# Conditioning joined to the block of the first layers and attention, its pieces spread over the first slots

**Profiler page.** One profiled execution on the slowest core, in us unless ns is written; L12 is line 12 of the kernel. 1 busy time (PEld: TensorE's weight loads), 2 busy tenths in 40 slices (PEclk: granted clock), 3 DMA queues, 4 the chain that ended last, 5 costly groups with the idle time before them and its releaser, 6 DMA issues. The chain is left out here.

```text
span 878.7 us, 21523 instructions
## 1 busy us (share of the span) xinstructions
PE 781.7 (89%) x7349; PEld 675.4 (77%) x7349; DVE 669.7 (76%) x2216; ACT 582.0 (66%) x1249; POOL 634.1 (72%) x532
## 2 busy tenths in 40 slices
PE   3669779877996999999999999999994999999996
PEld 1557668656775788878888787878773999999996
DVE  4366998999879999979999898989884455555541
ACT  2036565555545888879888798888882676766661
POOL 1033666777857999999999999999961355566563
PEclk9579999898997999999999999999996999999999
DMA  7840111110012656555565565655500000000000
GB/s 274 258 136 24 38 39 47 46 30 25 13 61 83 186 184 208 181 174 163 180 207 170 186 194 163 197 162 194 190 17 1 1 24 24 24 24 24 24 25 25
DMA packets 90009, 92.85 MB, mean 106 GB/s; under 512 B 7532, under 2 KB 85268, under 8 KB 89780
## 3 DMA queue, kind: packets, MB, share of 16 engines
q1 hardware_dynamic: 87860, 87.36, 31.3%
q10 hardware_dynamic: 1728, 3.15, 1.2%
q0 software_dynamic: 320, 1.05, 0.4%
HBM read 87.32 MB, written 4.23 MB: 104 GB/s over the span
## 5 line engine op out<-in xcount | busy, mean ns | idle before, releaser
L1401 POOL TENSOR_TENSOR b_bias<-b_bias,b_mask_sum 128x1024 f32<-128x1024 f32 (+1 forms) x134 | 304.7, 2313 | 1.3
L1202 ACT ACTIVATE b_prob<-b_prob,b_lowest 128x256 f32<-128x256 f32 x512 | 227.6, 503 | 19.9 <-DVE b_lowest L1299 18.8
L1299 DVE CUSTOM_DVE_ANT_0 b_prob<-ps,b_bias 128x256 f32<-128x256 f32 x512 | 193.4, 419 | 23.5 <-PE ps L1096 16.1
L1111 PE MATMUL ps<-ident,b_prob 128*128 128x128 f32 x1024 | 141.6, 279 | 7.6 <-ACT b_prob L1202 4.4
L1111 PEld LDWEIGHTS ps<-ident,b_prob 128*128 128x128 f32 x1024 | 114.3, 143 | 22.8 <-issue 11.7
L1309 DVE COPY b_pT<-ps 128x512 f32<-128x512 f32 x128 | 87.4, 683 | 1.2 <-PE ps L1111 0.9
L1211 ACT ACTIVATE b_pT<-ps 128x512 f32<-128x512 f32 x128 | 75.6, 590 | 16.3 <-PE ps L1111 16.2
L822 POOL TENSOR_TENSOR a_st<-a_st,halves 128x1 f32<-128x1 f32 x32 | 24.5, 766 | 72.6 <-DVE a_st L765 72.6
L418 PE MATMUL ps<-c_h_part,w_ff 128*128 128x256 f32 x256 | 74.2, 290 | 0.8 <-DVE c_h_part L1585 0.8
L420 PE MATMUL ps<-c_h_part,w_ff 128*128 128x256 f32 x256 | 73.4, 287 | 0.0
L419 PE MATMUL ps<-c_h_part,w_ff 128*128 128x256 f32 x256 | 73.2, 286 | 0.0
(11 more groups left out here) (197 smaller groups left out, 2122.1 us busy)
## 6 DMA issues: line engine op xcount, KB each, us to landing
b_bias<-in_fside_Bx16xSxS SPq DMA_DIRECT2D x64, 1024.0 KB, 5.3
x_lane<-in_x SPq DMA_DIRECT2D x16, 256.0 KB, 2.8
out<-c_rot SPq DMA_DIRECT2D x16, 256.0 KB, 2.1
a_ada<-ada_scratch ACTq DMA_DIRECT2D x12, 256.0 KB, 3.2
b_ff_raw<-in_ff SPq DMA_DIRECT2D x8, 256.0 KB, 5.2
rows<-in_rows SPq DMA_DIRECT2D x1, 1152.0 KB, 12.2
p_w<-in_L_cond_W SPq DMA_DIRECT2D x1, 1024.0 KB, 9.7
w_sr_w<-in_sr_w SPq DMA_DIRECT2D x2, 512.0 KB, 7.8
```

The costliest lines, as they stand in the source:

```text
L1111: last = pe.transpose(ps[:, T_BANK + x % 2, j * P:(j + 1) * P], prob[:, x % NP_, j * P:(j + 1) * P], t["ident"][:, :])
L1202: act.activation(prob[:, r, j * S:(j + 1) * S], prob[:, r, j * S:(j + 1) * S], ACT.Exp, bias=lowest[:, r, j:j + 1], scale=-1.0).then_inc(e ...
L1299: dve.tensor_tensor_reduce(prob[:, r, j * S:(j + 1) * S], ps[:, S_BANK + e, j * S:(j + 1) * S], bias[y % BURSTS][:, 2 * e + j, :], -1.0, 3 ...
L1401: done = pool.tensor_tensor(part, part, mask_sum[b % LANES][:, c:c + 1, :].to_broadcast([P, n, S]), ALU.add)
```

**Starting point.**

| what | before |
|---|---|
| median of three runs | 879.37 us (878.45 to 880.22) |
| the profiled execution, its span | 880.48 us, 878.7 us |
| busy: TensorE, VectorE, GpSimd, ScalarE | 781.7, 669.7, 634.1, 582.0 us |
| granted TensorE clock 10 to 20, 20 to 30, 30 to 40 us | 1.00, 0.79, 0.50 |
| vector steps of the angles, each | 0.17 to 0.28 us |
| sine of all angles; table load of ScalarE | 0.30 us; 1.28 us |
| hidden product; its silu; add behind the second product | 1.86; 0.77; 0.66 us |
| load of the second weight (1024 KB), issue to landing | 9.7 us |
| four scale and shift copies, each | 0.22 or 0.23 us |

**Reference program.**

```python
# noise time -> scale, shift (first layer)
emb = 5000.0 * t[:, None] * freqs[None, :]                 # 16 x 64
h = concat([sin(emb), cos(emb)], axis=1)                   # 16 x 128
h = silu(h @ W1 + b1)                                      # 16 x 512
h = h @ W2 + b2                                            # 16 x 512
scale, shift = h @ Wsc + bsc, h @ Wsh + bsh                # 16 x 256 each
out = silu(scale * layer_norm(x, gamma, beta) + shift)     # norm over both axes
out = out @ W_in + b_in
out = silu(scale * layer_norm(out, gamma, beta) + shift)
x1 = out @ W_out + b_out + x
# chosen layer, per sequence by itok_B_0_2; then a norm per token
x2 = layer_norm_tokens(x1 + chosen_mlp(x1)) * gamma1 + beta1
# step -> ada rows (used behind the second norm), sixteen-head attention with a
# bias of 16 x 256 x 256 per sequence, feed-forward, rotation by theta and phi
e = (step / 100 * 4000)[:, None] * freqs2[None, :]         # 16 x 128
ada = silu(concat([sin(e), cos(e)], axis=1)) @ W_ada + b_ada
```

**Change tried.** The conditioning is no longer a block: it hands one function per engine to the block of the first layers, and each of its pieces runs at a tick given in `START_AT`. Its scratch lies in the region that attention opens later, so the first attention loads wait for `cleared`. The one semaphore for eight small loads becomes one per use, every first-layer weight has its own, and the loads are issued in another order. The noise angles are made apart from the step and rotation angles. The remainders of the attention weights are taken by GpSimd, not VectorE, and all four weights have their own stage tiles. The four small products share one bank.

```diff
         lanes_at = nc.sbuf_base
-        with nc.cleanup_on_exit():
-            conditioning(nc, a, t, ps, ada, second, first)
         sb("lane_regions", [P, LANES_A * LANE // 4])
...
-            first_and_attention(nc, a, t, ps, ada, lanes, places, open_place)
+            first_and_attention(nc, a, t, ps, ada, lanes, places, open_place, Place(nc, once_at - OPEN, OPEN))
...
+    def early(sp):
+        def load(dst, src, done):
+            sp.dma_start(dst, src).then_inc(done, 16)
+        def tiled(name):
+            return a[name].rearrange("(k p) n -> p k n", p=P)
+        load(tb[:, :], a["condB_t"].partition_broadcast(P), noise_in)
+        load(consts[:, :], a["consts"], noise_in)
+        load(t["ident"][:, :], a["ident"], ident_in)
+        load_x(sp, a, t, 0, 0)
+        load(w1[:, 0, :], a["L0_cond_W1"], w_in["w1"])
+        load(vec_rows[:, :], a["vec_rows"], vecs_in)
+        load(w2[:, :, :], tiled("L0_cond_W2"), w_in["w2"])
+        for i, name in enumerate(("L0_cond_gamma", "L0_cond_beta")):
+            load(gb[:, i, :, :], a[name].rearrange("(c p) d -> p c d", p=P), gb_in)
+        load(wsc[:, :, :], tiled("L0_cond_Wsc"), w_in["wsc"])
+        load(wsh[:, :, :], tiled("L0_cond_Wsh"), w_in["wsh"])
+        load(w["W_in"][:, :, :], tiled("W_in"), whole_in["W_in"])
+        load_x(sp, a, t, 1, 1)
+        load(ti[:, :], a["itok_B_34_63"].partition_broadcast(P), angles_in)
+        load(arg[:, 3 * B:4 * B], a["condB_theta"].partition_broadcast(P), angles_in)
+        load(arg[:, 4 * B:5 * B], a["condB_phi"].partition_broadcast(P), angles_in)
+        load(t["cond"][:, :], a["itok_B_0_2"].rearrange("(o b) -> o b", o=1), cond_in)
+        load(t["rows"][:, :, :], a["rows"].partition_broadcast(P), rows_in)
+        load(w["W_out"][:, :, :], tiled("W_out"), whole_in["W_out"])
+        for l in range(2, LANES_A):
+            load_x(sp, a, t, l, l)
+        for n, _k, _m in first:
+            if n not in ("W_in", "W_out"):
+                load(w[n][:, :, :], tiled(n), whole_in[n])
+        load(bada[:, :], a["L2_cond_b_ada"].partition_broadcast(B), bada_in)
+        load(wada[:, :, :], tiled("L2_cond_W_ada"), w_in["wada"])
+        for i, (n, _k, _m) in enumerate(second):
+            load(stage[i][:, :, :], tiled(n), stage_in[i])
+    def sync(sp):
+        sp.wait_ge(ada_done, 2)
+        sp.dma_start(ada, ada_rows[:, :]).then_inc(ada_out, 16)
+        sp.wait_ge(ada_out, 16)
+    def cleared(sp):
+        for done, n in ((sc_done, 2 * DC), (lo_done, len(second)), (gbT_done, 2), (rot_done, 8)):
+            sp.wait_ge(done, n)
...
+        def low(i):
+            name = second[i][0]
+            raw = stage[i][:, :, :]
+            pool.wait_ge(hi_done, i + 1)
+            if factor(name) != 1.0:
+                pool.tensor_scalar(raw, raw, factor(name), 0.0, ALU.mult, ALU.add).then_inc(scaled, 1)
+                pool.wait_ge(scaled, 1)
+            pool.tensor_tensor(w[name][:, 1, :, :], raw, w[name][:, 0, :, :].bitcast(F32), ALU.subtract).then_inc(lo_done, 1)
...
+        def sin_noise():
             act.wait_ge(args_done, 1)
-            act.activation(trig[:, :], red[:, :], ACT.Sin).then_inc(sin_done, 1)
-            act.wait_ge(sin_done, 1)
-            act.activation(silu2[:, :, :], trig[:, B:3 * B].rearrange("p (c b) -> p c b", c=2),
-                           ACT.Silu).then_inc(silu2_done, 1)
+            act.activation(trig[:, 0:B], red[:, 0:B], ACT.Sin).then_inc(sin_done, 1)
...
+        def sin_rest():
+            act.wait_ge(args_done, 2)
+            act.activation(trig[:, B:], red[:, B:], ACT.Sin).then_inc(sin_done, 1)
+        def silu_step():
+            act.wait_ge(sin_done, 2)
+            act.activation(silu2[:, :, :], trig[:, B:3 * B].rearrange("p (c b) -> p c b", c=2),
+                           ACT.Silu).then_inc(silu2_done, 1)
...
+        def reduced(sin_part):
+            lo, hi = sin_part[0][0], sin_part[-1][1]
+            for p0, p1, turns, _angle in sin_part:
+                then(dve.tensor_scalar(turn[:, p0:p1], arg[:, p0:p1], 1.0 / TWO_PI, turns, ALU.mult, ALU.add))
+            then(dve.tensor_scalar(turn[:, lo:hi], turn[:, lo:hi], ROUND, None, ALU.add))
+            then(dve.tensor_scalar(turn[:, lo:hi], turn[:, lo:hi], -ROUND, None, ALU.add))
+            then(dve.scalar_tensor_tensor(red[:, lo:hi], turn[:, lo:hi], -PI_A, arg[:, lo:hi], ALU.mult, ALU.add))
+            then(dve.scalar_tensor_tensor(red[:, lo:hi], turn[:, lo:hi], -PI_B, red[:, lo:hi], ALU.mult, ALU.add))
+            then(dve.scalar_tensor_tensor(red[:, lo:hi], turn[:, lo:hi], -PI_C, red[:, lo:hi], ALU.mult, ALU.add))
+            for p0, p1, _turns, angle in sin_part:
+                then(dve.tensor_scalar(red[:, p0:p1], red[:, p0:p1], angle, SIN_EDGE, ALU.add, ALU.min))
+            dve.tensor_scalar(red[:, lo:hi], red[:, lo:hi], -SIN_EDGE, None, ALU.max).then_inc(args_done, 1)
+        def noise_args():
+            dve.wait_ge(noise_in, 32)
             then(dve.tensor_scalar(arg[:, 0:B], tb[:, :], 5000.0, consts[:, 0:1], ALU.mult, ALU.mult))
+            reduced(((0, B, consts[:, 2:3], consts[:, 3:4]),))
+        def step_args():
+            dve.wait_ge(angles_in, 48)
...
+        def rest_args():
+            reduced(((B, 2 * B, 0.0, 0.0), (2 * B, 3 * B, 0.25, np.pi / 2),
+                     (3 * B, 5 * B, 0.0, 0.0), (5 * B, 7 * B, 0.25, np.pi / 2)))
...
+START_AT = {
+    "fill": 0, "low": (195, 210, 225, 240),
+    "sin_noise": 0, "hidden": 20, "sin_rest": 82, "silu_step": 83, "high": (185, 200, 215, 230),
+    "noise_args": 0, "vectors": 9, "query_bias": 10, "gains": 33, "hidden2": 36, "scales": 48, "step_args": 50,
+    "rest_args": 64, "ada_rows": 150, "rotations": 110,
+    "turn_vectors": 5, "turn_gains": 15, "hidden_mm": 13, "hidden2_mm": 21, "scales_mm": 40, "ada_mm": 130,
+}
...
-def by_route(eng, cond, b, body, neither=None):
+def by_route(eng, ready, cond, b, body, neither=None):
+    eng.wait_ge(ready, 16)
...
+            start.early(sp)
+            start.sync(sp)
             one.early(sp)
+            one.sync(sp, range(1, 2))
+            start.cleared(sp)
             two.early(sp)
-            one.sync(sp)
+            one.sync(sp, range(2, B // LANES_A))
             two.sync(sp)
...
+            begin, stages, pieces = start.tensor(pe), one.tensor(pe), two.tensor(pe)
             for k in ticks:
+                begin(k)
                 pieces(k - ATTENTION_AT)
                 stages(k)
...
+                if b == 0:
+                    pe.wait_ge(start.ident_in, 16)
+                    pe.wait_ge(start.fills, 2)
+                if b == 2:
+                    pe.wait_ge(start.gains, 2)
+                if b == 3:
+                    pe.wait_ge(start.scales, 2 * DC)
+                    pe.wait_ge(start.ada, 1)
...
+            if b == 0 and st_ == SILU0:
+                act.wait_ge(start.scales, 2 * DC)
```

More of the change, by code:

```diff
@@ L156, in load_x, with conditioning @@
     sp.dma_start(t["x"][l][:, :, :], a["x"][b].rearrange("(c p) d -> p c d", p=P)).then_inc(t["x_in"][l], 16)
-def conditioning(nc, a, t, ps, ada, split, whole):
+def conditioning(nc, a, t, ps, ada, place):
     w = t["w"]
[L162 to L258, removed]
@@ new lines, in conditioning, with sb, sem @@
+    first, second = weight_shapes()
+    ROW_BANK, GB_BANK, SMALL_BANK, ADA_BANK = 6, 4, 6, 7
+    VEC_AT, H1_AT, H2_AT, SC_AT = 0, 64, 128, 192
+    def sb(name, shape, dt=F32):
+        return place.tile(name, shape, dt)
+    def sem(name):
+        return nc.alloc_semaphore(name)
+    stage = [sb(f"p_stage{i}", [P, DC, D]) for i in range(len(second))]
+    w1 = sb("p_w1", [P, 1, EH])
+    w2 = sb("p_w2", [P, HC, EH])
+    wsc = sb("p_wsc", [P, HC, D])
+    wsh = sb("p_wsh", [P, HC, D])
+    wada = sb("p_wada", [P, DC, 2 * D])
@@ new lines, in conditioning @@
+    vec_rows = sb("p_vec_rows", [NVEC, P])
+    gb = sb("p_gb", [P, 2, TC, D])
+    bada = sb("p_bada", [B, 2 * D])
+    consts = sb("p_consts", [P, 4])
+    tb = sb("p_tb", [P, B])
+    ti = sb("p_ti", [P, B], I32)
+    dv = sb("p_divide", [P, 6, B])
+    NA = 7 * B
+    arg = sb("p_arg", [P, NA])
+    turn = sb("p_turn", [P, NA])
+    red = sb("p_red", [P, NA])
+    trig = sb("p_trig", [P, NA])
+    silu2 = sb("p_silu2", [P, 2, B])
+    h1 = sb("p_h1", [P, HC, B])
+    h2 = sb("p_h2", [P, HC, B])
@@ new lines, in conditioning @@
+    ada_rows = sb("p_ada_rows", [B, 2 * D])
+    ident_in, noise_in, angles_in, bada_in = sem("p_ident_in"), sem("p_noise_in"), sem("p_angles_in"), sem("p_bada_in")
+    vecs_in = sem("p_vecs_in")
+    rows_in = sem("p_rows_in")
+    cond_in = sem("p_cond_in")
+    gb_in = sem("p_gb_in")
+    w_in = {n: sem(f"p_in_{n}") for n in ("w1", "w2", "wsc", "wsh", "wada")}
+    whole_in = {n: sem(f"p_in_{n}") for n, _k, _m in first}
+    stage_in = [sem(f"p_stage_in{i}") for i in range(len(second))]
+    hi_done = sem("p_hi_done")
@@ new lines, in conditioning @@
+    scaled = sem("p_scaled")
+    lo_done = sem("p_lo_done")
```

(182 more changed lines are left out.)

41 lines of the change are left out of this document (30 added, 11 removed).

**Effect.** New time over old: 0.9932, so faster.

The changed kernel takes 875.08 us (871.83 to 876.19, seven runs) against 879.84 us (878.38 to 883.9, seven runs) before: the ratio is 0.9932, 95% interval 0.9908 to 0.9956. It is faster by 4.8 us, where 15 to 16 us were forecast. The profiled execution took 875.08 us, with a span of 873.3 us.

The account below looks back on a forecast made before the run. First layers were taken as bound by VectorE, attention by GpSimd, all behind the opening block; a first silu 15 to 19 us earlier (middle 17), less 2 given back, nets 15 to 16 us: 863.8 us, range 858 to 869.5.

Parts of the forecast that it names:

- the new chain: Conditioning, from the noise loads to the first lane's first silu: 17.5 us behind loads landing at about 5, so 22.5 us.
- a late weight: In the conditioning chain: if the 1 MB second weight lands late, the first silu comes at up to 26 us.
- What was taken to be done meanwhile: Before the first silu: lane 0's statistics and transposes are done beside the conditioning chain, with no time added for them.
- two more table loads: On ScalarE: two more table loads of 1.28 us, where there is slack; counted among what is given back.
- What is given back: First layers: step and rest angles (about 6 us, 4.4 fitting VectorE's wait), ada product, table loads; 2 us on the path.
- before GpSimd is the limit: Weight splits on GpSimd, 71% busy from 100 us, fall before it is the limit; no further cost was put on them.
- Nothing later absorbs it: Stages after the first silu: the same streams order them, so the net 15 to 16 us reaches the end.

**Why the prediction was right in direction and wrong in size.**

- **Main cause.** The chain of the conditioning, from the noise time to the first silu of the first lane, sets when the first layers start. The change brought that silu only to 30.63 us from 41.41, a lead of 10.8 where 15 to 19 were forecast, because the new chain ended 8.1 us later than the 22.5 that was summed; 2.9 us more went at the second lane, to the weight remainders in GpSimd's order. So the time fell by 4.8 us, from 879.84 to 875.08, and not by 15 to 16. That a shorter chain pays was shown with three of the four parts of the second product left out (the scales are then other numbers) and the remainders put into a later idle stretch of GpSimd: the silu came at 26.06, the lead at the end of the first layers was 14.1, and the time was 866.9 us, 13.8 below the 880.69 of the kernel before beside it.
- **The step that failed first: the length of the new chain.** The prediction summed durations from the trace before, 17.5 us behind a load at 5 us, and had the silu at 22.5, or 26 with a late weight. Eight us were missing. From the changed kernel's rows, in us:
  - the load came at 3.64: 1.4 gained;
  - TensorE's first transposes and the copy of the vectors stood ahead of the hidden product, which began at 7.16 where the sine ended at 5.92: 1.2 lost;
  - a table load of ScalarE lay between the hidden product and its silu: 1.4 lost;
  - the wait for beta's load and the transposes of gamma and beta lay between that silu's end at 11.17 and the second product at 14.58: 3.4 lost;
  - the second product took 6.85 instead of 3.93: 2.9 lost;
  - the last step of the norm stood behind the copies of the scales: 0.7 lost.

  The sum is 8.2, against a difference of 8.1.
- **What was taken to be done meanwhile was in the chain.** The prediction had lane 0's statistics and transposes done beside the chain, and two more table loads on ScalarE where there is slack. There is no table load more, 39 in both kernels; but the one that the hidden layer's silu needs, which before ran at 16.89 us beside the hidden product, now began at 9.11, behind it. And TensorE stood still for beta: with gamma and beta loaded ahead of the 1 MB second weight the transposes ran at 9.49 us instead of 12.81. Then the weight was what TensorE waited for, until 13.26, and the silu came at 29.44. The prediction had allowed for a late weight, but not for a load that only stands ahead in TensorE's order.
- **A duration was taken over without its clock.** In the trace before, the second product took 3.93 us with the ada product (3.60 us of 512-column products from 18.81 us) just ahead of it, and a weight load took 192 ns. The change moves the ada product behind it: TensorE idles 3.39 us ahead of the transposes, and a weight load takes 333 ns. With four 512-column products added ahead of it, the second product took 3.64 us. So the clock set the pace; by their durations these are its two levels, 1.2 and 2.4 GHz. The granted clock does not show it: it reads 1.00 from 14 to 26 us in the changed kernel, although the first product of the scales takes 3.60 us there as it does before, at a granted clock of 0.50. The Trainium skill, page "TensorE: Matmul & The Clock Gate", section "Seeing it yourself", says that clock events in traces have been observed to be unreliable on trn2; this trace agrees, with 1.00 granted from 14 to 22 us beside weight loads of 333 ns.
- **What is given back was put at 2 us and was 4 to 6.** For the angles and the ada pieces 2 us was about right: at the first lane's second silu (44.76 us, before 53.33) the lead was 8.6, 2.2 less than at the first. Of that 1.2 came back by the first x1, a lead of 9.8, with TensorE's clock higher behind the moved ada product: the product with `W_in` took 1.99 us at a granted 1.00, before 3.78 at 0.50. The weight remainders are what was missed. They were said to fall before GpSimd is the limit, by its busy share of 71%. It is not the limit there, but it is in the chain: the second lane's reciprocal root waited behind 4 us of scaling and remainders, VectorE waited 1.67 us for it, and from the first x1 to the second it took 13.06 us instead of 10.21. With the remainders moved to a stretch where GpSimd is idle it took 10.21 again, and the time was 872.59 us. The Trainium skill, page "GPSIMD Engine Reference", section "8. Key points", says that GpSimd shares its SBUF interfaces with VectorE, with contention where a VectorE instruction has two SBUF inputs; the trace agrees, since VectorE's two-input operation took 1.69 us beside a remainder and 0.75 without one.
- **"Nothing later absorbs it" held to about 2 us.** Stretches of lower clock lie elsewhere in each trace, and where they do the lead moves by up to 1.8 us either way. In the changed kernel it went from 6.3 to 4.7 us where the clock was granted 0.50 and 0.83 from 125 to 135 us (the kernel before: 0.66 and 1.00 from 130 to 140), and back from 4.2 to 6.0 where it was granted 1.00 from 245 to 250 us (before: 0.66 from 250 to 255). A small gain in the chain can be lost in this way: 1.2 us from the added products, 1.2 us from loading gamma and beta first, and 1.8 us from the added products on top of the late remainders were all gone at the third lane; the 4.0 us of the shortened second product were not. The lead at the last sum of the first layers and the gain in the median agree to 1.4 us in all five changed kernels that were timed in several runs.
- **Not settled.** Where those stretches of lower clock fall, and how to keep them away, was not tried; nor was a chain with the second product whole and the clock up from the start without delay, nor one with the silu's table load ahead of the hidden product.

**What to carry to other kernels.**

A chain that is lifted out of a block is not the sum of its old durations: list, for each in-order engine, what now stands ahead of each link, with the landing of its load, and take matmul durations only from a stretch where the same work ran in front. A busy share says nothing on a piece put between two links of another chain; put it where that engine idles, as here, where the same four remainders took 2.9 us of the second lane's lead at one place in the order and none at the next. Before a prologue is moved, ask what it warmed up.

**What the hardware showed that was not expected.**

- The granted-clock column read 1.00 for 14 to 22 us while the weight loads of the second product took 333 ns, against 192 ns when 512-column products ran just ahead. A column at its full value early in a trace needs the durations beside it.
- Four products of 512 columns in f32 are eight in the trace and took 6.04 us, nearly twice the 3.4 that had been free.
- A table load on ScalarE cost 1.28 us and no more: it began at 9.11, 0.09 us after the end of the hidden product, and its silu at 10.40. It did not begin while the engine waited for that product, from 5.92 on.
